# Hybrid attention / TTT / MoE block, one core: set-up loads reordered, preparations spread over GpSimd and ScalarE, the separate block for the first tokens taken out

**Profile.** One profiled execution on the slowest core, in us unless ns is written; L12 is line 12 of the kernel. 1 busy time (PEld: TensorE's weight loads), 2 busy tenths in 40 slices (PEclk: granted clock), 3 DMA queues, 4 the chain that ended last, 5 costly groups with the idle time before them and its releaser, 6 DMA issues.

```text
span 1535.7 us, 27317 instructions
## 1 busy us (share of the span) xinstructions
PE 1403.9 (91%) x10557; PEld 970.7 (63%) x10597; DVE 1103.4 (72%) x3090; ACT 685.7 (45%) x1279; POOL 399.4 (26%) x586
## 2 busy tenths in 40 slices
PE   3499989999899998999999998999989999999998
PEld 2266666666666666666666666666666666666665
DVE  2767876769666796668776787676976679666785
ACT  3134544345433554336543454434543355433652
POOL 2031431124220350204402143112512035020440
PEclk9799999999999999999999999999999999999999
DMA  7000000000000000000000000000000000000000
GB/s 209 8 1 1 2 8 8 1 1 1 8 8 1 1 1 8 8 1 1 2 15 1 1 2 8 8 1 1 2 8 8 1 1 2 8 8 1 2 1 7
DMA packets 21424, 13.96 MB, mean 9 GB/s; under 512 B 8080, under 2 KB 20160, under 8 KB 21296
## 3 DMA queue, kind: packets, MB, share of 16 engines
q1 hardware_dynamic: 17136, 7.30, 1.9%
q10 hardware_dynamic: 3664, 3.55, 0.8%
q0 software_dynamic: 496, 1.37, 0.3%
HBM read 10.11 MB, written 2.10 MB: 8 GB/s over the span
## 4 chain that ended last, share of the span: by engine, by line
PE 78%; DVE 12%; ACT 3%; issue 1%; DMA 0%; SPq 0%
PE PS L793 10%; PE PS L580 9%; PE PS L872 7%; PE PS L582 7%; PE PS L581 7%; PE PS L867 6%; PE PS L923 4%; PE PS L542 3%; PE PS L902 3%; PE PS L912 2%; PE PS L784 2%; PE PS L851 2%; PE PS L607 2%; PE PS L859 1%; PE PS L662 1%
## 5 line engine op out<-in xcount | busy, mean ns | idle before, releaser
L793 PE MATMUL PS<-wdT,region 128*128 128x128 f32 x1152 | 163.7, 286 | 12.0 <-DVE region L1458 9.0
L793 PEld LDWEIGHTS PS<-wdT,region 128*128 128x128 f32 x1152 | 138.7, 191 | 48.6 <-DVE region L1458 20.6
L872 PEld LDWEIGHTS PS<-Wst,region 128*64 128x64 f32 x1792 | 95.5, 136 | 84.9 <-issue 42.5
L1059 ACT ACTIVATE region<-PS 128x512 f32<-128x512 f32 x144 | 86.1, 598 | 140.0 <-PE PS L582 139.8
L1458 DVE TENSOR_TENSOR region<-region,PS 128x512 f32<-128x512 f32 x128 | 87.9, 687 | 63.2 <-PE PS L784 63.2
L872 PE MATMUL PS<-Wst,region 128*64 128x128 f32 x1792 | 122.6, 279 | 0.0
L1095 ACT ACTIVATE region<-PS 128x512 f32<-128x512 f32 x128 | 76.4, 597 | 100.6 <-PE PS L872 100.4
L1450 DVE TENSOR_TENSOR region<-region,PS 128x512 f32<-128x512 f32 x144 | 97.9, 680 | 28.2 <-ACT region L1059 27.0
L1621 POOL TENSOR_TENSOR region<-region,s 128x512 f32<-128x512 f32 x64 | 66.7, 1043 | 197.2 <-DVE s L1525 197.2
L1487 DVE TENSOR_REDUCE var<-region 128x8 f32<-128x512 f32 x128 | 86.9, 679 | 42.1 <-ACT region L1095 42.1
L867 PE MATMUL PS<-Est,sum 128*128 128x512 f32 x224 | 115.0, 595 | 0.0
(11 more groups left out here) (313 smaller groups left out, 3373.0 us busy)
## 6 DMA issues: line engine op xcount, KB each, us to landing
x<-L_attn_a_x SPq DMA_DIRECT2D x16, 128.0 KB, 2.8
out<-region SPq DMA_DIRECT2D x16, 128.0 KB, 2.5
region<-L_attn_b_wq ACTq DMA_DIRECT2D x1, 512.0 KB, 5.0
region<-L_ffn_Wg SPq DMA_DIRECT2D x1, 512.0 KB, 5.9
region<-L_ffn_Wu SPq DMA_DIRECT2D x1, 512.0 KB, 15.1
region<-L_attn_b_wk ACTq DMA_DIRECT2D x1, 512.0 KB, 7.8
region<-L_ffn_Wd SPq DMA_DIRECT2D x1, 512.0 KB, 21.6
region<-L_attn_b_wv ACTq DMA_DIRECT2D x1, 512.0 KB, 10.9
```

What stands on the lines that cost most here:

```text
L793: last = pe.matmul(PS[:, 0, c * P:(c + 1) * P], hid[k][:, c * P:(c + 1) * P], wdT[:, order[k], :], start=(k == 0 and c == 0), stop=(k == B ...
L872: last = pe.matmul(o[b * CHUNK:(b + 1) * CHUNK, h * P:(h + 1) * P], xT[:, hp, a:a + CHUNK], Wst[:, b, hp, :], start=False, stop=True, skip ...
L1059: act.activation(sg[k % 3], PS[:, 2 + k % 2, :], ACT.Silu).then_inc(S["sg_ready"], 1)
```

**Timings so far.**

| | before |
|---|---|
| median of 3 timed runs | 1541.5 us (1539.33 to 1543.96) |
| the profiled execution: own time | 1537.48 us |
| the profiled execution: span | 1535.7 us |
| mean granted TensorE clock | 0.974 of full |
| PE busy | 1403.9 us, 91% |
| DVE busy | 1103.4 us, 72% |
| ACT busy | 685.7 us, 45% |
| POOL busy | 399.4 us, 26% |
| loads and stores | 10.11 MB read, 2.10 MB written |

**Task.**

```python
x = x + attention_a(layernorm(x))     # 16 heads of 8, windows of 128, 64, 32, 16, 8, 4, ...; gated
x = x + ffn(layernorm(x))             # 16 experts, top 4 of 2 of 4 groups, one shared expert
x = x + ttt(layernorm(x))             # below
x = x + ffn(layernorm(x))
# ttt: H, HD, K = 16, 64, 64; for each chunk of 64 tokens, carry (W, bb) from (W1, b1):
lr = sigmoid(einsum('bhkc,hcd->bhkd', xk_c, theta) + tb)
eta = clip(1/arange(1, K+1) + alpha, 0) * lr / HD
Z1 = xk_c @ W + bb;  x_hat = (Z1 - mu) / std
grad_output = g * x_hat + be - (xv_c - xk_c);  gxh = grad_output * g
grad_x = (HD*gxh - gxh.sum(-1) - x_hat*(gxh*x_hat).sum(-1)) / (HD*std)
W, bb = W - einsum('bhkc,bhkd->bhcd', eta*xk_c, grad_x), bb - (eta*grad_x).sum(-2)
Zq = xq_c @ W + bb;  out = xq_c + g*((Zq - mu2)/std2) + be      # then out @ wo
```

**Modification.** The loads of wq, wk, the experts' gate, up and down weights get a semaphore each, and TensorE waits for each only ahead of its own transposes. The order of the transposes follows the order of the loads; the down weights are loaded last. The first tokens are loaded in the first block, behind the up weights. VectorE takes the centring of the start state first; gamma * beta with its three parts, `gg_rep` and the scaling of `wo` go to GpSimd; the high parts of `wt` and `wz` and a scaling of `b_start` go to ScalarE. The second block is gone, its memsets are in the first.

```diff
@@ -206,6 +206,9 @@
...
+    ld = {n: sem("ld_" + n) for n in ("wq", "wk", "gate", "up", "down")}
+    wt_ready, b_centred, wz_hi, pool_su, x_in = sem("wt_ready"), sem("b_centred"), sem("wz_hi"), sem("pool_su"), sem("x_in")
+    xin = t["L0_attn_a_x"].rearrange("(i b) (c n) d -> i b n c d", b=2, n=CHUNK)
...
@@ -237,22 +240,27 @@
...
-            (raw_g, t["L0_ffn_Wg"].rearrange("(m a) i h -> (a i) m h", a=2)),
-            (raw_u, t["L0_ffn_Wu"].rearrange("(m a) i h -> (a i) m h", a=2)),
-            (raw_d.rearrange("p (e i) -> p e i", e=E), t["L0_ffn_Wd"].rearrange("e h i -> h e i")),
...
-    fills = [(raw_gw[0:E, :], gateT)]
-    for m in range(MT):
-        fills += [(raw_g[:, m, :], wgT[:, :, m, :]), (raw_u[:, m, :], wuT[:, :, m, :]),
-                  (raw_d[:, m * P:(m + 1) * P], wdT[:, m, :])]
-    fills += [(raw_sg, wgT[:, :, MT, :]), (raw_su, wuT[:, :, MT, :]), (raw_sd, wdT[:, MT, :])]
-    FFN_FILLS = len(fills)
-    fills += [(wq_raw[:, h * P:(h + 1) * P], wqT[:, h, :]) for h in range(HP)]
-    fills += [(wk_raw[:, h * P:(h + 1) * P], wkT[:, h, :]) for h in range(HP)]
+    raw_gate = (raw_g, t["L0_ffn_Wg"].rearrange("(m a) i h -> (a i) m h", a=2))
+    raw_up = (raw_u, t["L0_ffn_Wu"].rearrange("(m a) i h -> (a i) m h", a=2))
+    raw_down = (raw_d.rearrange("p (e i) -> p e i", e=E), t["L0_ffn_Wd"].rearrange("e h i -> h e i"))
+    fills = [(raw_gw[0:E, :], gateT), (raw_sg, wgT[:, :, MT, :]), (raw_su, wuT[:, :, MT, :]), (raw_sd, wdT[:, MT, :])]
+    first_of = {}
+    def fill(name, items):
+        first_of[len(fills)] = name
+        fills.extend(items)
+    fill("wq", [(wq_raw[:, h * P:(h + 1) * P], wqT[:, h, :]) for h in range(HP)])
+    fill("gate", [(raw_g[:, m, :], wgT[:, :, m, :]) for m in range(MT)])
+    fill("wk", [(wk_raw[:, h * P:(h + 1) * P], wkT[:, h, :]) for h in range(HP)])
+    fill("up", [(raw_u[:, m, :], wuT[:, :, m, :]) for m in range(MT)])
+    fill("down", [(raw_d[:, m * P:(m + 1) * P], wdT[:, m, :]) for m in range(MT)])
+    LAST_UP = len(fills) - MT
...
-    ttts = [(wq_raw, t["L0_attn_b_wq"]), (wk_raw, t["L0_attn_b_wk"]), (wv_raw, t["L0_attn_b_wv"]),
+    ttts = [(wv_raw, t["L0_attn_b_wv"]),
...
@@ -276,7 +284,7 @@
...
-    TTT_ACT, SMALL_POOL = 7, 12
+    TTT_ACT, SMALL_POOL = 5, 12
...
@@ -292,10 +300,15 @@
         def _(sp):
...
+            sp.dma_start(*raw_gate).then_inc(ld["gate"], 16)
+            sp.dma_start(*raw_up).then_inc(ld["up"], 16)
+            for b in range(2):
+                sp.dma_start(x[b * CHUNK:(b + 1) * CHUNK], xin[0, b]).then_inc(x_in, 16)
...
+            sp.dma_start(*raw_down).then_inc(ld["down"], 16)
...
@@ -305,6 +318,8 @@
...
         def _(act):
...
+            act.dma_start(wq_raw, t["L0_attn_b_wq"]).then_inc(ld["wq"], 16)
+            act.dma_start(wk_raw, t["L0_attn_b_wk"]).then_inc(ld["wk"], 16)
...
@@ -312,9 +327,15 @@
             for n, (src, dst) in enumerate(fills):
...
-            act.wait_ge(ld_ttt, 16 * len(ttts))
...
+            act.wait_ge(wt_ready, 1)
+            act.activation(wt[:, 0, :], wv_raw, ACT.Copy).then_inc(w_hi, 1)
+            act.wait_ge(b_centred, 1)
+            act.activation(b_start, b_start, ACT.Copy, scale=1.0 / CHUNK)
+            act.wait_ge(wz_ps, 1)
+            for k in range(2):
+                act.activation(wz[:, 0, half(k)], PS[:, 6 + k, :], ACT.Copy).then_inc(wz_hi, 1)
...
@@ -324,19 +345,37 @@
...
+            pool.memset(xpad[:, :, 0:NARROW - 1], 0.0)
+            pool.memset(rowmax, 0.0)
+            pool.memset(values[:, :, :, 0:HD + 1], 1.0)
+            pool.memset(values[:, :, :, HD + 1:32], 0.0)
...
             pool.tensor_copy(be_all, be_col.unsqueeze(2).to_broadcast([P, HP, P])).then_inc(be_spread, 1)
+            done = [0]
+            def link(ins):
+                done[0] += 1
+                ins.then_inc(pool_su, 1)
+                pool.wait_ge(pool_su, done[0])
+            link(pool.tensor_tensor(xk[0], g_rep, be_rep, ALU.mult))
+            three_parts(pool, link, xk[0], xk[1], rowsb[0:3])
+            pool.memset(warm, 0.0).then_inc(rows_ready, 1)
+            pool.tensor_tensor(gg_rep, g_rep, g_rep, ALU.mult)
+            pool.wait_ge(wqo_ps, 1)
+            pool.tensor_tensor(wo, wo, g_col.unsqueeze(2).to_broadcast([P, HP, CH]), ALU.mult)
...
         def _(pe):
...
             for n, (src, dst) in enumerate(fills):
-                if n == FFN_FILLS:
-                    pe.wait_ge(ld_ttt, 16 * len(ttts))
+                if n in first_of:
+                    pe.wait_ge(ld[first_of[n]], 16)
...
@@ -344,6 +383,7 @@
...
+            pe.wait_ge(ld_ttt, 16 * len(ttts))
...
@@ -372,31 +412,6 @@
...
-            link(dve.tensor_tensor(tmp, wk_raw, th_rep, ALU.mult))
-            dve.reduce_sum(w_lr, heads(tmp), AX.X)
-            link(dve.tensor_tensor(rate, rate, mean16[:, 0:1], ALU.add))
-            link(dve.tensor_scalar(rate, rate, 0.0, 1.0 / AD, ALU.max, ALU.mult))
-            link(dve.tensor_tensor(tmp, wk_raw, wv_raw, ALU.subtract))
-            link(dve.tensor_tensor(wv_raw, tmp, g_rep, ALU.mult))
-            dve.wait_ge(w_hi, len(fills) + 2)
-            dve.wait_ge(ld_small, 16 * (len(small) - SMALL_POOL))
-            dve.wait_ge(ld_small_pool, 16 * SMALL_POOL)
-            link(dve.tensor_scalar(pickb, pick[:, 0, :], btwice[:, 1:2], None, ALU.mult))
-            dve.tensor_tensor(pickb, pickb, pick[:, 1, :], ALU.add)
-            dve.tensor_tensor(bq_wide, btwice[:, 0:1], pick[:, 2, 0:1], ALU.mult)
-            for src, dst in ((wq_raw, wq), (wk_raw, wk), (wv_raw, wt)):
-                if dst is wt:
-                    link(dve.tensor_copy(dst[:, 0, :], src))
-                dve.tensor_tensor(dst[:, 1, :], src, dst[:, 0, :].bitcast(fp32), ALU.subtract)
-            dve.wait_ge(ld_small_pool, 16 * SMALL_POOL)
-            dve.tensor_tensor(gg_rep, g_rep, g_rep, ALU.mult)
-            link(dve.tensor_tensor(tmp2, g_rep, be_rep, ALU.mult))
-            three_parts(dve, link, tmp2, tmp, rowsb[0:3])
-            dve.tensor_copy(mean16[0:1, 0:1], rate[0:1, 0:1]).then_inc(rows_ready, 1)
...
@@ -405,19 +420,36 @@
...
             last.then_inc(start_centred, 1)
+            link(dve.tensor_tensor(tmp, wk_raw, wv_raw, ALU.subtract))
+            dve.tensor_tensor(wv_raw, tmp, g_rep, ALU.mult).then_inc(wt_ready, 1)
+            link(dve.reduce_sum(tmp2[:, 0:AH], heads(b_start), AX.X))
+            link(dve.tensor_scalar(tmp2[:, 0:AH], tmp2[:, 0:AH], 1.0 / AD, None, ALU.mult))
+            dve.tensor_tensor(heads(b_start), heads(b_start),
+                              tmp2[:, 0:AH].unsqueeze(2).to_broadcast([P, AH, AD]), ALU.subtract).then_inc(b_centred, 1)
+            link(dve.tensor_tensor(tmp, wk_raw, th_rep, ALU.mult))
+            dve.reduce_sum(w_lr, heads(tmp), AX.X)
+            link(dve.tensor_tensor(rate, rate, mean16[:, 0:1], ALU.add))
+            link(dve.tensor_scalar(rate, rate, 0.0, 1.0 / AD, ALU.max, ALU.mult))
+            dve.wait_ge(w_hi, len(fills) + 3)
+            dve.wait_ge(wt_ready, 1)
+            for src, dst in ((wq_raw, wq), (wk_raw, wk), (wv_raw, wt)):
+                dve.tensor_tensor(dst[:, 1, :], src, dst[:, 0, :].bitcast(fp32), ALU.subtract)
+            dve.wait_ge(ld_small, 16 * (len(small) - SMALL_POOL))
+            dve.wait_ge(ld_small_pool, 16 * SMALL_POOL)
+            link(dve.tensor_scalar(pickb, pick[:, 0, :], btwice[:, 1:2], None, ALU.mult))
+            dve.tensor_tensor(pickb, pickb, pick[:, 1, :], ALU.add)
+            dve.tensor_tensor(bq_wide, btwice[:, 0:1], pick[:, 2, 0:1], ALU.mult)
             dve.wait_ge(wqo_ps, 1)
...
-            link(dve.tensor_tensor(wo, wo, g_col.unsqueeze(2).to_broadcast([P, HP, CH]), ALU.mult))
-            link(dve.reduce_sum(tmp2[:, 0:AH], heads(b_start), AX.X))
-            link(dve.tensor_scalar(tmp2[:, 0:AH], tmp2[:, 0:AH], 1.0 / AD, None, ALU.mult))
-            link(dve.tensor_tensor(heads(b_start), heads(b_start),
-                                   tmp2[:, 0:AH].unsqueeze(2).to_broadcast([P, AH, AD]), ALU.subtract))
-            link(dve.tensor_scalar(b_start, b_start, 1.0 / CHUNK, None, ALU.mult))
-            dve.wait_ge(wz_ps, 1)
...
-                link(dve.tensor_copy(wz[:, 0, half(k)], PS[:, 6 + k, :]))
+                dve.wait_ge(wz_hi, k + 1)
...
@@ -448,25 +480,9 @@
...
-    xin = t["L0_attn_a_x"].rearrange("(i b) (c n) d -> i b n c d", b=2, n=CHUNK)
...
-    x_in, x_out = sem("x_in"), sem("x_out")
-    with nc.Block() as block:
-        @block.gpsimd
-        def _(pool):
-            pool.memset(xpad[:, :, 0:NARROW - 1], 0.0)
-            pool.memset(rowmax, 0.0)
-            pool.memset(values[:, :, :, 0:HD + 1], 1.0)
-            pool.memset(values[:, :, :, HD + 1:32], 0.0)
-        @block.sync
-        def _(sp):
-            for b in range(2):
-                sp.dma_start(x[b * CHUNK:(b + 1) * CHUNK], xin[0, b]).then_inc(x_in, 16)
+    x_out = sem("x_out")
...
```

**Estimate beforehand.** TensorE was taken to bound the unchanged main block, VectorE the set-up. Gains of 15.9 us in the set-up and 2.0 us at the step lead from 1541.5 to 1523.6 us, called 1524 us, range 1519 to 1530 us.

**Outcome.** New time over old: 0.9945, so faster.

The changed kernel takes 1531.96 us (median of 5 runs, 1529.66 to 1533.76), the kernel before 1541.5 us (median of 5 runs taken with them). The ratio is 0.9945 with a 95% interval of 0.9924 to 0.9965: 5.4 to 11.7 us less, where 17.5 us less was forecast (1524 us).

The account below looks back on a forecast made before the run.

Parts of the forecast that it names:

- VectorE's set-up chain: Set-up: VectorE's unbroken work after the last fills, 29.0 us, would lose 11.3 us and end at 46.7 us.
- The four terms of the forecast: VectorE's set-up sheds gamma*beta and gamma*gamma 2.4 us, three parts 4.5, scaling of wo 1.2, copies of wt, b_start, wz 3.4.
- the overlap: Set-up: GpSimd works from 29 to 46 us, about level with VectorE, and its results do not hold VectorE up.
- The contrary case that was named: Set-up: GpSimd takes over twice as long, holds the block end until about 65 us, giving 1543 us; slower had chance 0.02.
- The start of the chain: Set-up: VectorE's chain starts when the ttt loads have landed, at 29 us, 4.5 us sooner.
- The step into the main block: Between set-up and main block: second block gone, tokens long landed, 2.0 us gained.
- The sum: Whole kernel: 15.9 us from the set-up plus 2.0 us from the step, 17.9 us, giving 1523.6 us.

**Why the prediction was right in its direction and wrong in its size.**

The direction was right (faster, by more than 0.3%), the size was not: 1524 us with a range of 1519 to 1530 us was forecast, 1531.96 us measured.

**Main cause.** The forecast took VectorE's set-up chain from 29.0 us to 17.7 us by subtracting the operations that left it. The subtraction came out: with the work given to GpSimd left out altogether, the chain took 17.67 us. (The four terms of the forecast add up to 11.5 us and not to the 11.3 us that it used; measured are 8.1 us for the work given to GpSimd, forecast at 8.1, and 3.2 us for the rest, chiefly the copies given to ScalarE, forecast at 3.4.) With GpSimd doing that work beside it, the chain took 27.0 us. The 9.3 us between are VectorE's operations standing until a GpSimd instruction ended: a subtraction of 128x1024 took 3.04 us instead of 1.23, one of 64x512 took 2.88 us instead of 0.68. Left out, the work also left the kernel at 1525.45 us, 0.9858 of the kernel before, where the changed kernel took 0.9945. The work itself had cost VectorE 8.1 us, so handing it over bought nothing: put back on VectorE, the chain took 25.8 us. Of the 11.3 us by which the chain was to shorten, 2.0 us remained: 3.2 us gained outside GpSimd's work, less 1.2 us lost by handing that over.

The step that failed is the overlap: the forecast said that GpSimd's results do not hold VectorE up, and put the time that VectorE loses while GpSimd runs at nothing. The sentence was true of the results and not of the running, which cost 9.3 us. The contrary case that was named, GpSimd slowed beside a busy VectorE until it ends last, had the direction of the harm wrong: GpSimd ended at 47.97 us, near the 46 us forecast, and VectorE was the one that paid.

The traces show more closely what stands. Operations with two inputs in SBUF, copies (1.14 us instead of 0.42) and scalings (1.28 us instead of 0.16) were held; reductions were not (1.21 us beside a GpSimd multiplication). With GpSimd busy for 18.42 us on memsets, which read nothing, the two-input operations took their 1.23 and 0.68 us again and the chain 19.3 us. The Trainium skill, "SBUF — State Buffer", section "Who interferes with whom", says that VectorE and GpSimd share a pair of ports held for a whole instruction, that VectorE with two SBUF inputs contends with a GpSimd instruction that reads but not with one that only writes, and that a reduction never does. The trace agrees on each of the three: 3.04 us beside GpSimd's subtraction, 1.23 us beside memsets, 1.21 us for the reduction.

**The start of the chain: partly right.** The ttt loads were expected at 29 us, by putting the down weights behind them; they landed at about 30.2 us, as before the change. What was under-priced is the tokens' load, put ahead of them in the same block: with the tokens loaded in a block of their own again, the chain began at 29.14 us. The chain still began 3.35 us sooner (4.5 us forecast), because the fills no longer lay ahead of it. Only part of that was worth anything: with the loads and waits of before, the chain began 3.9 us later and ended 1.5 us later, since part of GpSimd's work had passed by then beside fills that it doesn't hold (0.29 us each).

**The step into the main block: under-estimated.** 2.0 us were forecast, 2.8 us were gained: from VectorE's last set-up operation to the first key scaling 5.8 us instead of 8.6. Putting the second block back behind the changed set-up made it 9.6 us; 1.1 us of those 3.8 came back at the start of the chain, so the block's removal is worth 2.7 us in all.

**The sum.** Forecast 15.9 us in the set-up and 2.0 us in the step, 17.9 us. Measured in the traces: 3.35 us at the start, 2.0 us in the chain and 2.8 us in the step, 8.2 us in all; in the timed runs 5.4 to 11.7 us.

**Open.** The moves to ScalarE were not tried alone; ScalarE's copy of wt stands in the trace at 1.06 us, and the chain without GpSimd's work came out as their subtraction says. Whether the waiting makes GpSimd's work a loss of 1.2 us or merely no gain is not settled by the timed runs, whose spread is wider. The memsets were run once, and they leave out arithmetic as well as reading; that reading is what counts rests also on GpSimd's plain casts, which held VectorE's copies.

**What to carry to other kernels.**

Before moving an operation from VectorE to GpSimd to run beside it, price it twice: what VectorE sheds, and what its remaining two-input operations, copies and scalings will wait while GpSimd reads. Here 8.1 us shed cost 9.3 us of waiting. The traces show no such cost beside reductions and beside operations with one input from PSUM; whether the move pays there, or where VectorE is idle, was not tried here. To find the loss in a profile, look for operations whose duration is longer than elsewhere for the same shape and whose end follows a GpSimd instruction's.

**What the runs showed of the hardware that was not expected.**

- The wait is counted as VectorE's busy time: in the set-up stretch VectorE looked full (26.51 us of 27.10) while over a third of it was waiting.
- A scaling of 64x8 took 1.28 us behind a GpSimd subtraction of a single row, 1x1024, that took 2.18 us. What counts is how long the GpSimd instruction runs, and one partition of 1024 columns runs nearly as long as 128 (2.35 us).
- Beside GpSimd's memsets the copies were only touched (0.51 us instead of 0.42), though one scaling of 64x8 took 1.26 us.
- The waiting goes both ways: a subtraction of 64x512 that started together with a GpSimd cast took its 0.69 us, and the cast, 0.89 us by itself as worked out from three of them, took 1.58 us.
